# Repeating a token matmul on TensorE between the token chunks and the loop

**Profile.** How to read it: one execution, slowest core, us unless ns; L and a number is a source line. 1 busy time by engine, 2 the same in 40 slices (tenths; PEclk the granted TensorE clock), 3 DMA queues, 4 the chain that set the end, 5 groups by cost and what they waited for, 6 DMA issues and landing times.

```text
span 667.9 us, 18097 instructions
## 1 busy us (share of the span) xinstructions
PE 601.4 (90%) x4896; PEld 500.9 (75%) x4897; DVE 373.7 (56%) x1242; ACT 404.0 (60%) x1209; POOL 339.1 (51%) x404
## 2 busy tenths in 40 slices
PE   3769898999999889999999999999999999996897
PEld 1447677777776467677789899999999989895863
DVE  1535767888888343724144555555555555453396
ACT  2748999999998444443355555555555555453471
POOL 0069910046777767877434444444444444342493
PEclk9657999999898889999999999999999999998999
DMA  8992000011111111231122222222222225449044
GB/s 174 334 259 103 1 3 2 2 33 35 46 49 48 45 38 44 71 78 47 42 77 58 63 64 62 61 63 63 65 63 59 63 60 140 97 112 231 30 128 119
DMA packets 51396, 52.22 MB, mean 78 GB/s; under 512 B 11171, under 2 KB 43324, under 8 KB 50804
## 3 DMA queue, kind: packets, MB, share of 16 engines
q1 hardware_dynamic: 23272, 26.41, 14.9%
q0 software_dynamic: 10496, 16.95, 8.8%
q10 hardware_dynamic: 17559, 8.00, 5.3%
HBM read 32.42 MB, written 21.00 MB: 80 GB/s over the span
## 4 chain that ended last, share of the span: by engine, by line
PE 53%; ACT 18%; POOL 9%; issue 9%; DMA 7%; DVE 1%; SPq 1%; ACTq 0%; POOLq 0%; DVEq 0%
PE ps L802 19%; PE ps L791 17%; ACT w_flat L877 9%; POOL ordered L471 9%; DMA xg<-ordered 5%; PE ps L606 2%; PE ps L782 2%; PE ps L823 2%; PE ps L619 2%; ACT w_flat L885 2%; ACT q_t L909 2%; DMA w_flat<-xT 2%; PE ps L715 1%; ACT o_t L916 1%; PE ps L543 1%
## 5 line engine op out<-in xcount | busy, mean ns | idle before, releaser
L959 ACT ACTIVATE hg_t<-ps,w_flat 128x128 f32<-128x128 f32 x544 | 155.5, 369 | 151.7 <-PE ps L791 151.0
L508 POOL DMA_INDIRECT results<-pad_v,xg x136 | 131.9, 970 | 177.0 <-DVE pad_v L1332 173.6
L802 PE MATMUL ps<-w_all,hg_t 128*128 x1088 | 152.9, 284 | 12.4 <-issue 9.6
L471 POOL DMA_INDIRECT ordered<-store,slot_u x128 | 134.3, 1050 | 39.2 <-issue 34.6
L802 PEld LDWEIGHTS ps<-w_all,hg_t 128*128 128x128 f32 x1088 | 132.3, 192 | 26.3 <-issue 24.8
L791 PE MATMUL ps<-w_flat 128*128 128x128 f32 x1088 | 145.2, 277 | 0.0
L1313 DVE COPY w_flat<-w_all 128x644 f32 x136 | 88.5, 651 | 82.0 <-issue 81.9
L791 PEld LDWEIGHTS ps<-w_flat 128*128 128x128 f32 x1088 | 133.0, 193 | 0.6 <-issue 0.2
L877 ACT ACTIVATE w_flat<-ps,top_s,krec 121x121 f32<-121x121 f32 x256 | 96.1, 487 | 0.8 <-DVE top_s L1157 0.8
L1332 DVE TENSOR_TENSOR pad_v<-ps,w_flat 128x128 f32<-128x128 f32 x136 | 39.7, 292 | 57.1 <-PE ps L802 54.0
L867 ACT ACTIVATE act_t<-ps,cols_sb 128x484 f32<-128x484 f32 x64 | 40.9, 666 | 39.6 <-PE ps L606 34.6
(11 more groups left out here) (176 smaller groups left out, 785.0 us busy)
## 6 DMA issues: line engine op xcount, KB each, us to landing
xg<-ordered ACTq DMA_DIRECT2D x120, 64.5 KB, 1.8
w_all<-results SPq DMA_DIRECT2D x3, 1792.0 KB
w_all<-re_w SPq DMA_DIRECT2D x4, 1024.0 KB, 8.5
w_all<-re_w SPq DMA_DIRECT2D x16, 256.0 KB, 7.3
results<-pad_v,xg POOLq DMA_INDIRECT x136
ordered<-store,slot_u POOLq DMA_INDIRECT x128
w_all<-results SPq DMA_DIRECT2D x8, 224.0 KB
y<-y_all SPq DMA_DIRECT2D x8, 224.0 KB
```

The lines of the kernel that those rows point to most:

```text
L471: pool.indirect_dma_start(ordered, bass.IndirectOffsetOnAxis(ap=slot_u[:, k, b:b + 1], axis=0), x2_rows[:, b, :], None).then_inc(sorted_in ...
L508: pool.indirect_dma_start(results, bass.IndirectOffsetOnAxis(ap=xg_ids[:, t % U, C:C + 1], axis=0), yg[:, t % R, :], None).then_inc(yg_out ...
L802: mm = nc.tensor.matmul(ps[:, 4 + r % 2, 0:C], hg_t[:, r % 4, fb, :], w_all[:, e, at:at + C], start=(fb == 0), stop=(fb == FB - 1))
L959: g = nc.scalar.activation(hg_t[:, q % 4, fb, :], ps[:, 2 + q % 2, fb * TS:(fb + 1) * TS], ACT.Gelu, bias=w_t[:, q % 4, F + fb:F + fb + 1])
```

**Old kernel.**

| what | value |
|---|---|
| time, median of 3 (lowest to highest) | 670.76 us (669.9 to 670.91) |
| the profiled execution: time / span | 669.68 us / 667.9 us |
| busy TensorE / ScalarE / VectorE / GpSimd, share of the span | 90% / 60% / 56% / 51% |
| shortest step between two token chunks' activations (17.58 to 18.39 us) | 0.81 us |
| last token chunk's activation starts | 20.23 us |
| first transposes (L543) start, after 4.07 us without work | 24.26 us |
| one chunk on ScalarE between there and the loop: normalise 0.70, copy 0.59 us | 1.29 us |
| last copy (L851) starts | 34.37 us |
| copies of the bias row on ScalarE start | 37.67 and 38.77 us |
| granted TensorE clock from 24.2 to 58 us / from 60 to 80 us | 0.50 / 1.00 |

**Computes.**

```python
Tp = T - DILATION * (CONTEXT - 1)                       # 121
frames = jnp.concatenate([x[:, i:i + Tp, :] for i in range(CONTEXT)], axis=-1)
h = jax.nn.relu(jnp.einsum('btf,of->bto', frames, W) + b)
mean = jnp.mean(h, axis=(0, 1))
var = jnp.mean(jnp.square(h - mean), axis=(0, 1))
y = gamma * (h - mean) * jax.lax.rsqrt(var + BN_EPS) + beta
...
h = y
h = h + attention(layernorm(h), Wq, bq, Wk, bk, Wv, bv, Wo, bo)
h = h + experts(layernorm(h), ...)
```

**Patch.** A helper multiplies the first token chunk's windows with the token weights once more, into bank PT1 of PSUM, where nothing reads the outcome before it is overwritten. It signals nobody and waits for nobody. It is called eight times after the last token chunk, once after each chunk's transposes, six times ahead of the wait for the first copy of the bias row, and twice ahead of the wait for the second: 24 repeats in all.

```diff
@@ -533,6 +533,11 @@
                     pe.wait_ge(frames_in[c // (NCH // 2)], 16 * CTX)
                 tok_chunk(c, c % 2)
 
+            def keep_going(n):
+                for _ in range(n):
+                    nc.tensor.matmul(ps[:, PT1, 0:CW], tokw_sb[:, :], windows[:, 0:CB, 0:S], start=True, stop=True)
+
+            keep_going(8)
 
             pe.wait_ge(params_in, 32)
 
@@ -543,12 +548,15 @@
                     mm = nc.tensor.transpose(ps[0:S, 2 + c % 2, s * C:(s + 1) * C],
                                              yt[:, c % 2, s * S:(s + 1) * S], ident)
                 mm.then_inc(y_psum, 1)
+                keep_going(1)
 
 
             nc.tensor.matmul(ps[0:1, MD, 0:C], column("bv"), wo, start=True, stop=False)
             nc.tensor.matmul(ps[0:1, MD, 0:C], ones[0:1, 0:1], bo, start=False, stop=True).then_inc(bo_psum, 1)
+            keep_going(6)
             pe.wait_ge(bo_sb, 1)
             nc.tensor.matmul(ps[0:S, MD, 0:C], ones, bo_v[:, :], start=True, stop=True).then_inc(bo_psum, 1)
+            keep_going(2)
             pe.wait_ge(bo_sb, 2)
```

**Effect.** The edit cost 0.72% of the run time.

The changed kernel took 673.89 us (median; 671.49 to 679.22), the kernel before 669.9 us over the same runs: ratio 1.0072, interval 1.0046 to 1.0098. It is slower: by about 4.8 us by that ratio, by 4.0 us by the two medians. The profiled execution took 673.98 us with a span of 672.2 us, against 669.68 and 667.9 us before.

A forecast was written before the change was run, and what follows sets the result against it. Before the loop, waits chain through ScalarE, VectorE and GpSimd with TensorE often idle; ScalarE bounds full-clock slots. About 5.2 us lost less 4.5 us regained gave +0.7 us; predicted 671.5 us, between 669.3 and 674.8.

The forecast's parts named there:

- likeliest case: Whole kernel: time within 0.2% of the kernel before, chance 0.47, against 0.15 faster and 0.38 slower.
- some 5.2 us lost ahead of the loop: Between token chunks and loop: the repeats make the loop's first transpose, at 40.09 us before, about 5.2 us late.
- some 4.5 us given back in it: Two loop slots at full clock give back 2.5 us, the ramp before them about 2 us, if the clock stays up.
- the way that the forecast had named against itself: Thin ramp: the clock falls again, most of the gain goes, about 674.5 us; chance of any slower result 0.38.
- The cost of a repeat: On TensorE: two token chunks came 0.81 us apart, so each repeat should cost about 0.82 us.
- Eight of them hold back the first transposes: After the token chunks: eight repeats run from 20.2 to about 26.7 us, delaying the first transposes (24.26 us) by 2.4 us.
- One after each chunk's transposes: Transposes plus repeat take 1.4 us a chunk against ScalarE's 1.29, so the last copy comes about 2.7 us late.
- Six more put off the third bias matmul: Before the bias matmul, which had waited 2.61 us: six repeats (4.9 us) start it about 2.6 us later still.
- The clock gives back 4.5 us: Ramp and first loop slots: full instead of half clock returns about 2 us and 2.5 us, if it stays up.
- two sources of gain: Two loop slots at full instead of half clock, 2.5 us; the ramp before them, halved matmuls on the chain, about 2 us.
- the slot of 6.33 us: Loop slot taken as running at half clock, against 5.04 us at full clock, which is ScalarE's own time.
- +0.7: Whole kernel: the sum of the cost ahead of the loop and the clock's gain, in us, reaching the end.

**Why the prediction was right in its range and missed in its likeliest case.**

The forecast was 671.5 us, between 669.3 and 674.8, most likely no change: some 5.2 us lost ahead of the loop, some 4.5 us given back in it by a clock that stays at full. Measured were 673.89 us, slower by 0.72% (0.46 to 0.98%). The range held; the likeliest case did not, and what happened is the way that the forecast had named against itself, at about 674.5 us: the clock falls again in the thin first slots. That the time lies so near is in part luck: that way let most of the gain go, while the traced kernel kept 2.6 of the 4.5 us, and the steps below account for 1.8 us of its loss.

The main cause of the loss is that the repeats stand in TensorE's own order ahead of matmuls that other engines wait for, and outlast the idle time they were to fill. In the changed kernel's chain of waits between 20 and 46 us the repeats are 76.8%, and the loop's first transpose comes 4.45 us later, counted from the last token chunk. Without the six repeats before the bias row, the kernel was 2.8 us faster (668.65 against 671.42 us, both with the long add that GpSimd does in the loop cut into 16), and its loop began 2.81 us earlier. In the two traced executions the clock, which fell sooner and for longer without the six, used this lead up; in executions with a like mean granted clock (0.982 to 0.987) it is there, 664.53 to 666.38 us against 668.50 to 671.07.

Step by step, in the traced executions and counted from the last token chunk:

- The cost of a repeat, 0.82 us at full clock: right, 0.82 us.
- Eight of them hold back the first transposes by 2.4 us: right, 2.3 us.
- One after each chunk's transposes makes TensorE the bound there, 1.4 us a chunk against ScalarE's 1.29, the last copy 2.7 us late: too large. A chunk took 1.26 us (transposes 0.44, repeat 0.82), no more than ScalarE needs, and the copy came 1.6 us late.
- Six more put off the third bias matmul by 2.6 us beyond that: right, 2.8 us. In all the loop began 4.45 us late, where 5.2 was forecast.
- The clock gives back 4.5 us: this is the step that failed. The granted clock, 1.00 (2.4 GHz) up to the loop, fell to 0.50 (1.2 GHz) near 51.5 us, in a stretch, 46 to 52 us, in which TensorE worked 3.89 of 6 us with idle moments of 0.3 to 1.0 us between its groups, and came back near 61.7 us. Seven slots took 32.45 us instead of 35.06: 2.6 us given back, 1.6 of them in the first two. In two other pairs of kernels with and without the change, which differ from these only in GpSimd's add, it was 1.2 and 1.6 us, and the clock fell 5.4 and 3.2 us after the loop's first transpose, against 6.1 here. Of the forecast's two sources of gain, the slot of 6.33 us that it took for half clock was not wholly that: the clock of the kernel before came back near 59.7 us (0.65 granted from 59 to 60 us), not 59.3, and the slot ran from 57.02 to 63.35. One that lay at half clock almost from end to end (53.13 to 59.84 us, by the loop's first transposes) took 6.71 us; in the kernel before with the add cut into 16, whose clock came back at 53.0 us, the same slot took 5.27.

So the sum is 4.5 to 5.0 us lost and 1.2 to 2.6 us returned, a loss of 1.8 to 3.3 us where +0.7 was forecast. The medians of the three pairs lie 3.5 to 4.7 us apart (4.8 by the ratio of the first). What is left, 0.2 to 2.2 us, is of the size by which single executions differ, and was not pinned to a cause; in the traced pair it holds 3.9 us lost in the two slots of a collision, told below, less 1.4 us that the kernel before lost by a later half clock of its own. The Trainium skill (TensorE: Matmul & The Clock Gate, A second HAM failure mode: psum-queue depth-cycling) describes a kernel whose clock swings because TensorE pauses for moments between groups of matmuls; the trace agrees in that the clock fell in slots whose gaps were 1.0 us at most. That the gaps are the reason, no run shows.

What the forecast did not have at all is the collision in the loop: in the traced execution a small VectorE scaling stood 3.48 us behind GpSimd's long add, 1.21 us in the kernel before, and the clock fell to half for 7 us after it. It looks like the missing part of the loss, but by the medians it is about half a microsecond of it, which their scatter does not resolve: with the add cut to one expert's bias row (the other 15 are left out), so that no scaling stood longer than 0.45 us, the change still cost 3.5 us (667.72 to 671.20 us), and both kernels became 2 to 3 us faster.

With fewer repeats, five instead of eight after the token chunks, none after the chunks' transposes, three instead of six and one instead of two ahead of the waits for the bias row (and the same short add), the kernel took 663.76 us, 7.4 us less than with all of them and 4.0 less than with none. That the clock is what it gains by was not shown: in the one execution traced, its longest, the clock had fallen before the loop. It is likely: its four quickest executions (661.82 to 664.02 us) had a mean granted clock of 0.975 to 0.979, the kernel without repeats 0.956 to 0.967.

**What to carry to other kernels.**

Work that only keeps an engine busy cost nothing here where it ended as the next true operand came (five repeats ahead of the first transposes), and nearly all of its overhang where it did not (six repeats, 5.09 us in a gap of 2.19, put the loop off by 2.81). So count it in the time of a gap at the clock that it will run at, and look after the change whether the engine's waits vanished (too much) or shrank (right). A clock that was kept up has to survive the next thin stretch too: take the gain from a stretch where rows show that it stays. When a trace shows one striking collision, remove it from both kernels before blaming the change for it. And a single traced execution can be one of the longest: set its time and its mean granted clock beside those of the others before reading a gain from it.

**What the runs showed of the hardware.**

A VectorE operation that reads two operands from SBUF did not end while GpSimd's add of 128x2048 ran: 3.48 us in the changed kernel and 1.21 us in the kernel before for one of 0.16 us, each ending with the add. An operation that read PSUM kept its pace beside it (the maximum of 121x484 took 0.66 us in the middle of it). Cut into 16, the add released VectorE only piece by piece: six operations of 0.15 to 0.27 us took 0.38 to 0.49 us, one among them that has a single tensor operand. The Trainium skill (GPSIMD Engine Reference, Specifications) states that GpSimd's SBUF interfaces are shared with VectorE, with contention for VectorE instructions in a 2-port perf mode or with two SBUF inputs; the trace agrees for those with two inputs, with these numbers. Whether the one with a single tensor operand ran in such a mode, no run shows.

TensorE's clock can fall in a stretch that looks full. In the kernel before it stood at half from 169 to 172.3 us in the middle of the steady loop, after a stretch (166 to 168 us) in which TensorE was busy 1.70 of 2 us, and that one slot took 6.70 us instead of 5.3. After a short idle time of TensorE in the loop (1.90 us, in the kernels with and without the change that have the add cut into 16) it fell in the one with the change and stayed in the other. The fall behind the token chunks is not fixed either: in the kernel before it came 2.0 us after the last chunk's matmuls ended (20.19 to 22.16 us), and in the one with the short add, whose TensorE program is the same, 5.0 us after them (20.25 to 25.22).
